# Modes stored by the channels of a row tile, and another order of issue on SyncE

### Which function is being tuned?

```python
def layer0(x):                                   # n = group norm, 32 groups
    n = gn(x)
    X = rfft2(n)[modes: 32 rows x 16 columns]
    Y = einsum("bixy,ioxy->boxy", X, w0)         # one 64 x 64 matrix per mode
    return x + silu(irfft2(Y) + n @ W_res + b_res)

def layer1(x):
    X = rfft2(gn(x))[modes: 32 rows x 17 columns]
    Y = einsum("xyij,bxyj->bxyi", kernel, X)
    return x + irfft2(Y)
```

### What does the change do?

The modes in DRAM get a dimension for the row tile, ahead of the mode row: y0 and y1 become [RI, B, KY, NG, ROWS, C / NG]. mix_modes writes its results to PSUM and SBUF with the row tile outside the mode, so that a store from one partition consists of NG pieces (of 256 B in layer 0 and 512 B in layer 1) in place of one of 1 KB. The loads of the inverse transforms fetch for each row tile its own channels only; the tile for them in SBUF shrinks from C to C / NG channels, and in the third pass the copies go by real and imaginary part (17 partitions each) instead of 32 and 2 partitions. In the second pass SyncE's loop is written with the load of chunk n + 2 at the head of step n, and the load of u moves from step 1 to step 2 of a half image. At the start of this pass the first four chunks of x are issued ahead of the first modes, and half of these modes go on ScalarE's queue.

```diff
+        self.CG = C // groups
...
+        def mode(row, m):
+            return row.rearrange("p (g m c) -> p m g c", g=NG, m=4)[:, m]
+        def groups(row):
+            return row.rearrange("p (g n) -> p g n", g=NG)
+        def to(r, first, n):
+            return y_dram[:, r, :, first:first + n].rearrange("q g m c -> q g (m c)")
...
                     for g in range(4):
-                        store(y_dram[:, :, r, 4 * g:4 * g + 4], ys[32 * g + B:32 * g + ROW, y, 0], y)
-                    store(y_dram[:, :, r, 2 * S:], yh[B:ROW, y, 0:C], y)
+                        store(to(r, 4 * g, 4), groups(ys[32 * g + B:32 * g + ROW, y, 0]), y)
+                    store(to(r, 2 * S, 1), mode(yh[B:ROW, y], 0), y)
...
-                                    mm = nc.tensor.matmul(py[32 * g:32 * g + ROW, z, half, m * C:(m + 1) * C],
+                                    mm = nc.tensor.matmul(mode(py[32 * g:32 * g + ROW, z, half, 0:4 * C], m),
...
-                        act.dma_start(y_dram[:, :, r, S + 4 * g:S + 4 * g + 4], ys[32 * g:32 * g + RI * B, y, 1]).then_inc(stored[y], 16)
+                        act.dma_start(to(r, S + 4 * g, 4), groups(ys[32 * g:32 * g + RI * B, y, 1])).then_inc(stored[y], 16)
...
-        self.y = t.sb("y", [P, KG, C])
+        self.y = t.sb("y", [P, KG, lay.CG])
...
-    def load(self, sp, b):
+    def load(self, sp, b, tiles):
...
-        src = self.y_dram[b].rearrange("i y r c -> (i y) r c")
-        for g in range(lay.NG):
+        for g in tiles:
+            src = self.y_dram[:, b, :, g]
             y = self.y[lay.GP * g:lay.GP * g + lay.KYR]
             for dst, rows in ((0, slice(0, ROWS)), (ROWS, slice(1, 1 + LOW - ROWS)), (LOW, slice(0, ROWS)), (LOW + ROWS, slice(ROWS - 1, ROWS))):
-                sp.dma_start(y[:, dst:dst + rows.stop - rows.start], src[:, rows]).then_inc(self.loaded, 16)
+                sp.dma_start(y[:, dst:dst + rows.stop - rows.start], src[:, :, rows]).then_inc(self.loaded, 16)
...
-                mm = self.nc.tensor.matmul(self.bank(r, g)[0:KG, cc * P:(cc + 1) * P], self.y[rows, :, self.channel(r, g) + cc],
+                mm = self.nc.tensor.matmul(self.bank(r, g)[0:KG, cc * P:(cc + 1) * P], self.y[rows, :, GC * r + cc],
...
+                        v, ahead = divmod(PER * b + n + SLOTS - LAG, PER)
+                        if v < B and not (first and n < LAG):
+                            used = PER * b + n - LAG
+                            sp.wait_ge(summed, used + 1)
+                            sp.wait_ge(squared, 2 * (used + 1))
+                            sp.wait_ge(x1_stored[used % SLOTS], 16 * (used // SLOTS) + 16)
+                            load(v, ahead)
+                        if s == 2 and not (first and half == 0):
+                            u_load(b if half else b - 1, 1 - half)
                         if s == UNIT - 1 and new is not None:
-                            G.load(sp, new)
+                            G.load(sp, new, range(lay.NG))
                         if not (first and n == 0):
                             x1_store(*before)
                             t_store(*before)
-                        if s == 1 and not (first and half == 0):
-                            u_load(b if half else b - 1, 1 - half)
-                        if first and n == 0:
-                            load(0, SLOTS - 1)
-                        elif not (last and s + SLOTS - 1 >= UNIT):
-                            sp.wait_ge(summed, PER * b + n)
-                            sp.wait_ge(squared, 2 * (PER * b + n))
-                            sp.wait_ge(x1_stored[(n - 1) % SLOTS], 4 * 16 * b + 16 * ((n - 1) // SLOTS) + 16)
-                            ahead = n + SLOTS - 1
-                            load(*((b, ahead) if ahead < PER else (b + 1, ahead - PER)))
-
-                G.load(sp, 0)
-                for n in range(SLOTS - 1):
+                for n in range(SLOTS):
                     load(0, n)
+                G.load(sp, 0, range(0, lay.NG, 2))
...
             def _(act):
+                G.load(act, 0, range(1, lay.NG, 2))
                 G.first_scalar(act)
...
-        self.y = t.sb("y", [P, RP, C])
+        self.y = t.sb("y", [P, RP, lay.CG])
...
-            for part in (slice(0, 32), slice(32, lay.KYR)):
-                sp.dma_start(self.y[lay.GP * g + part.start:lay.GP * g + part.stop, 0:ROWS], src[part]).then_inc(self.loaded, 16)
+            for i in range(RI):
+                first = lay.GP * g + lay.KY * i
+                sp.dma_start(self.y[first:first + lay.KY, 0:ROWS], self.y_dram[i, b, :, g]).then_inc(self.loaded, 16)
...
-    y0 = scratch("y0", [B, RI, L0.KY, ROWS, C])
-    y1 = scratch("y1", [B, RI, L1.KY, ROWS, C])
+    y0 = scratch("y0", [RI, B, L0.KY, L0.NG, ROWS, L0.CG])
+    y1 = scratch("y1", [RI, B, L1.KY, L1.NG, ROWS, L1.CG])
```

More of the change, by code:

```diff
@@ L48, in __init__ @@
         self.GP = P // groups
-        self.RR = C // (groups * GC)
+        self.CG = C // groups
+        self.RR = self.CG // GC
         self.S = KN * self.KYR
@@ L401, in mix_modes @@
         xr = t.sb("xr", [P, 2, S, 4, B])
+        NG, CG = lay.NG, lay.CG
         ys = t.sb("ys", [P, YS, 2, 4 * C])
@@ L477, in _ @@
                     act.wait_ge(negative, r + 1)
-                    nc.scalar.activation(ys[0:ROW, y, 0, 0:C], py[0:ROW, z, 0, 0:C], ACT.Copy).then_inc(edged, 1)
-                    nc.scalar.activation(ys[0:ROW, y, 1, 0:C], yh[0:ROW, y, 0:C], ACT.Copy, scale=-1.0).then_inc(edged, 1)
+                    nc.scalar.activation(mode(ys[0:ROW, y, 0], 0), mode(py[0:ROW, z, 0, 0:4 * C], 0), ACT.Copy).then_inc(edged, 1)
+                    nc.scalar.activation(mode(ys[0:ROW, y, 1], 0), mode(yh[0:ROW, y], 0), ACT.Copy, scale=-1.0).then_inc(edged, 1)
                     act.wait_ge(edged, 2 * (r + 1))
                     for g in range(4):
-                        act.dma_start(y_dram[:, :, r, S + 4 * g:S + 4 * g + 4], ys[32 * g:32 * g + RI * B, y, 1]).then_inc(stored[y], 16)
+                        act.dma_start(to(r, S + 4 * g, 4), groups(ys[32 * g:32 * g + RI * B, y, 1])).then_inc(stored[y], 16)
             @block.vector
@@ L533, in _ @@
                         dve.wait_ge(biased, 1)
-                        nc.vector.scalar_tensor_tensor(out=ys[0:2 * B, 0, 0, 0:C], in0=bt[:], scalar=float(PIX),
-                                                       in1=ys[0:2 * B, 0, 0, 0:C], op0=ALU.mult, op1=ALU.add).then_inc(biased, 1)
+                        nc.vector.scalar_tensor_tensor(out=mode(ys[0:2 * B, 0, 0], 0), in0=bt[:].rearrange("p (g c) -> p g c", g=NG), scalar=float(PIX),
+                                                       in1=mode(ys[0:2 * B, 0, 0], 0), op0=ALU.mult, op1=ALU.add).then_inc(biased, 1)
                 if lay is L0:
@@ L636, in channel @@
     def channel(self, r, g):
-        return g * (C // self.lay.NG) + GC * r
+        return g * self.lay.CG + GC * r
     def tensor(self, pe, r, b, half):
@@ L715, in pixels0 @@
     SUB = 4
+    LAG = 2
     with Tiles(nc, "b") as t:
@@ L784, in body @@
                 def body(b, half, after, new):
-                    first, last = is_first(b), after is None
+                    first = is_first(b)
                     for s in range(UNIT):
@@ L1044, in __init__ @@
         self.nc, self.lay, self.k, self.y_dram = nc, lay, k, y_dram
-        self.RR = C // (lay.NG * self.GC)
-        self.y = t.sb("y", [P, RP, C])
+        self.RR = lay.CG // self.GC
+        self.y = t.sb("y", [P, RP, lay.CG])
         self.g = t.sb("g", [P, 2, P // BLK, C])
@@ L1070, in channel @@
     def channel(self, r, g):
-        return g * (C // self.lay.NG) + self.GC * r
+        return g * self.lay.CG + self.GC * r
     def tensor(self, pe, r, b, half):
@@ L1085, in tensor @@
                     w = half * P + a * n
-                    mm = self.nc.tensor.matmul(self.bank(r, g)[RP * a:RP * (a + 1), cc * n:(cc + 1) * n], self.y[rows, :, self.channel(r, g) + cc],
+                    mm = self.nc.tensor.matmul(self.bank(r, g)[RP * a:RP * (a + 1), cc * n:(cc + 1) * n], self.y[rows, :, self.GC * r + cc],
                                                self.k["inv_w1"][rows, w:w + n], start=True, stop=True, skip_group_check=True)
@@ L1213, in build @@
     t1 = scratch("t1", [B, ROWS, W, C])
-    y0 = scratch("y0", [B, RI, L0.KY, ROWS, C])
-    y1 = scratch("y1", [B, RI, L1.KY, ROWS, C])
+    y0 = scratch("y0", [RI, B, L0.KY, L0.NG, ROWS, L0.CG])
+    y1 = scratch("y1", [RI, B, L1.KY, L1.NG, ROWS, L1.CG])
     x1 = scratch("x1", [B, PER, P, J, WC * C])
-    by_part = lambda a: a.rearrange("b i y r c -> i b y r c")
+    by_row = lambda a: a.rearrange("i b y g r c -> (i b) y g r c")
     with Tiles(nc, "k") as t:
@@ L1234, in build @@
             forward0(nc, d, L0, k, arena, x, x_loaded, d["x"], spectrum, sq, wt)
-            mix_modes(nc, L0, "m0", k, sq, spectrum, by_part(y0), wt)
+            mix_modes(nc, L0, "m0", k, sq, spectrum, by_row(y0), wt)
         with Tiles(nc, "x1") as tx:
```

(2 more changed lines are left out.)

### Where does the old version spend its time?

One profiled execution on the slowest core, in us unless ns is written; L12 is line 12 of the kernel. 1 busy time (PEld: TensorE's weight loads), 2 busy tenths in 40 slices (PEclk: granted clock), 3 DMA queues, 4 the chain that ended last, 5 costly groups with the idle time before them and its releaser, 6 DMA issues. The chain is left out here.

```text
span 2768.7 us, 61447 instructions
## 1 busy us (share of the span) xinstructions
PE 2381.0 (86%) x24678; PEld 1642.8 (59%) x24678; DVE 1570.9 (57%) x1725; ACT 1159.5 (42%) x1697; POOL 1212.2 (44%) x644
## 2 busy tenths in 40 slices
PE   6999996388989989989899899999547988899999
PEld 2665565266777767767777677777434444444443
DVE  5988883265656656556566565665323444444445
ACT  5887771155545545455455454555111111111110
POOL 5876770056756657666576566768100000000000
PEclk9999996589999999999999999999755555555555
DMA  9998892448777777777776877777559999999998
GB/s 393 346 366 306 323 372 116 125 141 238 246 218 241 237 226 235 227 231 247 213 257 214 241 241 224 245 239 233 197 178 389 393 396 393 399 417 410 400 402 349
DMA packets 137910, 779.83 MB, mean 282 GB/s; under 512 B 18784, under 2 KB 40962, under 8 KB 50434
## 3 DMA queue, kind: packets, MB, share of 16 engines
q1 hardware_dynamic: 135258, 773.86, 79.6%
q10 hardware_dynamic: 2376, 2.16, 0.2%
HBM read 485.76 MB, written 290.20 MB: 280 GB/s over the span
## 5 line engine op out<-in xcount | busy, mean ns | idle before, releaser
L934 POOL TENSOR_TENSOR b_x<-b_x,b_sl 128x1024 f32<-128x1024 f32 x256 | 606.1, 2368 | 585.3 <-ACT b_sl L920 585.0
L1009 DVE COPY b_xt<-b_pt 128x512 f32<-128x512 f32 x512 | 353.9, 691 | 382.0 <-PE b_pt L827 335.2
L863 PEld LDWEIGHTS b_z<-k_wscaled,b_xt 128*128 128x128 f32 x4096 | 545.5, 194 | 21.9
L920 ACT ACTIVATE b_sl<-b_z 128x512 f32<-128x512 f32 x512 | 305.4, 597 | 577.3 <-PE b_z L863 563.0
L863 PE MATMUL b_z<-k_wscaled,b_xt 128*128 (+1 forms) x4096 | 545.9, 276 | 0.0
L1189 DVE TENSOR_TENSOR x_x<-x_x,p_z 128x1024 f32<-128x1024 f32 x256 | 312.8, 1222 | 372.0 <-PE p_z L1113 372.0
L1113 PE MATMUL p_z<-p_g,k_inv_h 33*128 33x512 f32 x1024 | 460.8, 1078 | 1.2 <-ACT p_g L1094 1.2
L827 PE MATMUL b_pt<-k_ident,b_x 128*128 128x128 f32 x2048 | 328.8, 284 | 124.0 <-DVE b_xt L1009 121.6
L827 PEld LDWEIGHTS b_pt<-k_ident,b_x 128*128 128x128 f32 x2048 | 230.1, 143 | 242.2 <-DVE b_xt L1009 148.5
L1094 ACT ACTIVATE p_g<-p_pg 128x512 f32<-128x512 f32 x128 | 76.0, 597 | 586.7 <-PE p_pg L1086 503.8
L946 POOL TENSOR_TENSOR b_red<-b_red,b_q 128x512 f32<-128x512 f32 x248 | 316.9, 1278 | 0.3
(11 more groups left out here) (77 smaller groups left out, 1835.6 us busy)
## 6 DMA issues: line engine op xcount, KB each, us to landing
w_arena<-in_x SPq DMA_DIRECT2D x128, 1024.0 KB, 6.0
b_x<-in_x SPq DMA_DIRECT2D x128, 1024.0 KB, 6.7
x<-b_x SPq DMA_DIRECT2D x128, 1024.0 KB, 8.8
x_x<-x SPq DMA_DIRECT2D x128, 1024.0 KB, 10.0
out<-x_x SPq DMA_DIRECT2D x128, 1024.0 KB, 7.7
m_w<-in_w SPq DMA_DIRECT2D x17, 1024.0 KB, 10.5
b_y<-y SPq DMA_DIRECT2D x64, 264.0 KB, 9.4
t<-b_ts SPq DMA_DIRECT2D x256, 66.0 KB
```

The lines of the kernel that those rows point to most:

```text
L863: mm = nc.tensor.matmul(z[:, i % 2, c * P:(c + 1) * P], xt[:, i % 2, c * P:(c + 1) * P], k["wscaled"][:, b], start=False, stop=True, skip_ ...
L920: nc.scalar.activation(sl[:, i % SB], z[:, i % 2], ACT.Silu).then_inc(silu, 1)
L934: nc.gpsimd.tensor_tensor(here, here, sl[:, J * a:J * (a + 1)], ALU.add).then_inc(added, 1)
L1009: nc.vector.tensor_copy(xt[:, i % 2], pt[:]).then_inc(turned_copied, 1)
```

### How fast was the old version?

| what | value |
|---|---|
| median of 3 runs | 2781.27 us (2780.61 to 2788.87) |
| profiled execution | 2770.47 us, span 2768.7 us |
| TensorE matmul (PE) busy | 2381.0 us, 86% |
| VectorE (DVE) busy | 1570.9 us, 57% |
| ScalarE (ACT) busy | 1159.5 us, 42% |
| GpSimd (POOL) busy | 1212.2 us, 44% |
| DMA queue of SyncE | 773.86 MB, 79.6% of 16 engines' span |

### Did it help?

The kernel now needs 1.2% more time.

The changed kernel takes 2817.88 us (2812.37 to 2819.6) against 2780.94 us: 1.0125 times as long, 95% interval 1.01 to 1.0149. It is slower by 37 us. The profiled executions have spans of 2816.5 and 2768.7 us; they differ by 47.8 us and not by 37, since the one before is some 10 us under the median of its kernel.

The account below looks back on a forecast made before the run. It priced changes mainly in PE's waits for modes and weights, with third-pass loads on the chain behind DMA engines 0.99 busy. Terms: -5.7 - 1.7 - 4 - 1.5 + 3 = -9.9 us, giving 2771 us, range 2755 to 2786 us.

Parts of the forecast that it names:

- The step that failed: Third pass, PE's waits for p_y: 0.29 of 0.57 MB off each load, 0.7 us at 402 GB/s, -5.7 us for 8 images.
- Zeroing the mode tile of the third pass: Third pass: zeroing p_y, 3.48 us on the chain, works on half the elements, -1.7 us.
- The start of the second pass: First wait for modes, 28.7 us: 5.0 MB at 393 GB/s instead of 3.1 MB at 232 GB/s, about -1.5 us.
- The order of issue: Second pass, SyncE's loop: same sequence cut at another point, almost nothing; u one chunk later, four x loads ahead at start.
- The rest of the second pass: Two later waits on b_y, 9.0 us: each load shrinks from 3.1 to 0.78 MB, -4 us.
- The mixing stages: Stores cut into four or two pieces per partition; second-layer weights, waited for 28.7 us, queue behind them: +3 us.
- The way to slower: Mixing stages: small pieces delay every weight load of the 17 rows by 1.5 us, +25 us, about 2793 us.

### Why was the prediction wrong?

**The main cause.** The changed kernel takes 2817.88 us in place of 2780.94 because in the third pass the modes of an image are loaded in transfers of 17 partitions, and a transfer whose outermost count (the size of its slowest dimension, here the partitions) is 17 moves at the rate of one DMA engine of 16. The rate falls to 27 to 37 GB/s while such loads run (424 GB/s otherwise), the modes of an image take 20 us to land in place of 9, and PE, whose chain sets the end of this pass, waits 163.7 us for them in place of 73.7; the pass grew by 70.8 us. Cutting the loads into 16 and 1 partitions, with nothing else changed, brought the wait back to 74.6 us and the kernel from 2817.88 to 2734.99 us; cutting the loads of the kernel before into 17 and 17 raised it from 2780.28 to 2937.57 us. The Trainium skill states the rule on "DMA: Bandwidth & Descriptors", in "Why a DMA increments its semaphore by 16 and not by 1": a transfer uses the largest number of engines, 16 at most, that divides the slowest dimension of both its sides. The traces agree for 17 (27 GB/s, one engine) and for 2 (about 50 GB/s, two).

**The step that failed.** The prediction took 0.29 MB off each third-pass load and priced it at the 402 GB/s of the stage, -5.7 us of waiting for 8 images. The bytes did halve, but the rate was not the stage's; the shape of the new transfer, in plain sight in the diff, was not looked at. The wait that this term stands for grew by 90.0 us, so the term was off by some 96 us and turned the sign. Nor would it have held with the fault cured: with loads of 16 and 1 partitions the wait is 74.6 us, where the kernel before has 73.7. A wait of 9 us an image did not shrink with the bytes.

**A term that the prediction lacks.** The sums of the third pass that read the mode tile, now half as wide, take PE 145.3 us in place of 167.2. With the loads cut into 16 and 1 the pass is 17 us shorter than before (675.5 against 692.5 us), and these sums are the one large item in that. They are as long as before in all runs with the wide tile and shorter in all with the narrow one; in the second pass, whose tile shrank to a quarter, the like sums stayed (106.4 and 106.2 us). By what means is not shown.

**Zeroing the mode tile of the third pass, -1.7 us.** Right: 3.48 us became 1.78 us.

**The start of the second pass, -1.5 us.** The prediction divided the bytes waited for by a rate, 5.0 MB at 393 GB/s in place of 3.1 MB at 232 GB/s; that gives -0.6 us, not -1.5. The start grew by 12.2 us. The first-layer loads now have an outermost count of 2 (real and imaginary part) and came at about 50 GB/s, not 393. With these loads cut by real and imaginary part, so that the count is 16, PE started 6.7 us earlier. The chunks of x ahead of the modes cost as well: with whole modes and the new order alone the longest wait grew from 28.7 to 39.2 us.

**The order of issue, called almost nothing.** Right for the steady part: the order alone left images 178 us apart and cost 10 us in all (2790.73 against 2780.28 us), which is that start. The name of the change points at a part that gains nothing.

**The rest of the second pass, -4 us.** The prediction expected the smaller loads to shorten 9 us of later waits for modes. The pass lost 12.5 us, and not from these waits: they are 10.1 us now. Before, VectorE stops for some 7 us once per image, just after the load of modes, for nothing that the profile shows; these stops are gone, and the images come about 174 us apart instead of 177.6. Shorter stops of ScalarE came in their place (38.2 us in 10, from 700 to 1700 us); with the modes loaded by 16 these went too, and this part of the pass lost another 18 us. Order alone did not remove VectorE's stops (36.3 us in 5 stops, 35.4 before), and the same bytes of modes in twice as many transfers made them longer (51.6 us in 5). That the stops depend on the loads of modes is shown; by what means is not. In one of them, from 818.8 to 825.8 us in the kernel before, the DMA engines are full (98.6% busy from 820 to 825 us with data alone), and three transfers of instructions run among the others; a wait for instructions behind the modes would fit, but nothing tested it.

**The mixing stages, +3 us.** They lost 22.6 us. The prediction counted pieces and thought weights would wait behind them; instead the outermost count of the stores went from 2 to 16, and an issue on ScalarE fell from 0.71 to 0.45 us. Four of them stand in each row's chain of the first mixing stage, and its 16 rows lost 13.7 us. In the second one the weights land in 6.1 us in place of 10.5 (medians); the profile no longer puts a wait of PE down to them, but PE's waits over both stages are as long as before under other names (66.6 against 68.6 us), so how its 8.9 us were gained is not shown. With the count of 16 and 1 KB pieces, without row tiles, the stages lost 22.4 us: the small pieces had no part in it.

**The way to slower.** It was seen as small pieces delaying the loads of weights (2793 us). The risk was in the change, but in another stage and another property of a transfer. With the fault cut away the change is worth -45 us and not -9.9; most of that difference is in the mixing stages, whose sign was wrong, and in the sums of the third pass that the prediction lacks.

### What carries over to other kernels?

Before pricing a transfer by bytes, read its outermost count on both sides: with 17 it moved at a sixteenth of the rate (27 of 424 GB/s), with 2 at an eighth (50), and with 16 neither limit was seen. Cutting off a remainder (16 + 1) mends it for the price of one more issue; here that turned +37 us into -45 us, and loading by 16 in the second pass too into -74 us. A layout that saves bytes is worth that only where the transfers it makes still spread.

### What did the runs show of the hardware?

Transfers that are issued just behind a load of count 17 land late too. In the changed kernel a load of modes is issued from 2221 us on; of those issued from 2226 to 2236 us, the time to landing was (KB each, median us):

```profile
x_x<-x SPq DMA_DIRECT2D x2, 1024.0 KB, 22.2
out<-x_x SPq DMA_DIRECT2D x1, 1024.0 KB, 21.0
```

Over the whole stretch from 2200 to 2600 us the medians are 10.9 and 8.8 us, and behind a load cut into 16 and 1 they were 12 us. A store counted 2 x 8 took ScalarE 0.71 us to issue, one counted 16 took 0.44 us. And loads into 32 partitions each were slow with the DMA engines busy: the first modes of the kernel before came at about 205 GB/s, and x right behind them, on 128 partitions and in pieces of about the same 8 KB, at 425 (505 to 560 us in 40 slices):

```profile
GB/s 54 42 4 48 41 22 18 44 37 4 45 44 5 141 277 199 204 212 201 241 198 209 200 206 222 375 435 423 435 423 423 363 6 0 12 0 0 0 0 0
```

No run separates the number of partitions from what else differs between the two.
